# A graph layer on one core: the branch for uncovered edges, the degree products, the edge columns and the last turns change places

**Trace summary.** How to read it: one execution, slowest core, us unless ns; L and a number is a source line. 1 busy time by engine, 2 the same in 40 slices (tenths; PEclk the granted TensorE clock), 3 DMA queues, 4 the chain that set the end, 5 groups by cost and what they waited for, 6 DMA issues and landing times.

```text
span 192.2 us, 3020 instructions
## 1 busy us (share of the span) xinstructions
PE 171.7 (89%) x1131; PEld 117.3 (61%) x1132; DVE 129.5 (67%) x309; ACT 90.0 (47%) x162; POOL 7.5 (4%) x22
## 2 busy tenths in 40 slices
PE   0489879999999999999999999199999999999990
PEld 0468758765467465566767777078467474564870
DVE  3786495999583857899657663970306987596662
ACT  3257944447793649997505315202905122204050
POOL 5081000000000000000000000000000000000000
PEclk9999979999999999999999999669999999999997
DMA  5989900000070000000000000000086004031045
GB/s 182 387 256 310 354 22 0 0 0 3 2 235 0 0 3 0 0 5 0 0 3 0 0 3 0 3 3 0 0 285 251 0 0 133 3 100 35 0 122 146
DMA packets 11883, 13.69 MB, mean 71 GB/s; under 512 B 1458, under 2 KB 6748, under 8 KB 11868
## 3 DMA queue, kind: packets, MB, share of 16 engines
q1 hardware_dynamic: 10476, 12.13, 19.4%
q10 hardware_dynamic: 1072, 1.10, 1.7%
q0 software_dynamic: 320, 0.26, 0.6%
HBM read 10.92 MB, written 2.56 MB: 70 GB/s over the span
## 4 chain that ended last, share of the span: by engine, by line
PE 77%; issue 7%; DVE 4%; DMA 4%; ACT 3%; POOL 2%; POOLq 1%; DVEq 0%; ACTq 0%
PE bank L944 22%; PE bank L684 17%; PE bank L617 5%; PE bank L727 5%; PE bank L638 4%; DMA r<-in_dst,rows 4%; PE bank L708 4%; PE bank L698 4%; PE bank L661 3%; PE bank L629 3%; PE bank L672 2%; PE bank L652 2%; PE bank L975 2%; POOL r L365 1%; PE bank L992 1%
## 5 line engine op out<-in xcount | busy, mean ns | idle before, releaser
L684 PE MATMUL bank<-wc,xs 128*128 128x512 f32 (+1 forms) x80 | 38.6, 609 | 0.2 <-DVE gl L1212 0.2
L944 PE MATMUL bank<-r,gl 128*128 128x512 f16 (+1 forms) x120 | 38.2, 338 | 0.0
L944 PE MATMUL bank<-r,gh 128*128 128x512 f16 (+1 forms) x120 | 38.1, 339 | 0.0
L1075 DVE TENSOR_TENSOR ohb<-iota,bcol 128x1280 f16<-128x1280 f16 x25 | 20.4, 817 | 4.2 <-PE bank L629 4.1
L684 PEld LDWEIGHTS bank<-wc,xs 128*128 128x128 f32 (+1 forms) x80 | 13.6, 187 | 10.9 <-issue 10.9
L386 ACT ACTIVATE r<-bank 128x500 f16<-128x500 f32 x25 | 18.6, 770 | 3.0 <-PE bank L629 3.0
L617 PE MATMUL bank<-hT,r 128*128 128x256 f32 x64 | 18.0, 447 | 0.7 <-issue 0.7
L944 PEld LDWEIGHTS bank<-r,gl 128*128 128x128 f16 x120 | 11.7, 97 | 9.2
L944 PEld LDWEIGHTS bank<-r,gh 128*128 128x128 f16 x120 | 11.6, 97 | 9.1
L617 PEld LDWEIGHTS bank<-hT,r 128*128 128x128 f32 x64 | 14.3, 228 | 3.7 <-ACT hT L377 1.1
L1351 DVE SCALAR_TENSOR_TENSOR r<-bank,cinv,r 128x512 f32<-128x512 f32 (+1 forms) x12 | 7.7, 646 | 12.8 <-ACT r L576 6.8
(11 more groups left out here) (175 smaller groups left out, 271.8 us busy)
## 6 DMA issues: line engine op xcount, KB each, us to landing
xs<-in_x SPq DMA_DIRECT2D x15, 256.0 KB, 4.9
out<-xs SPq DMA_DIRECT2D x7, 256.0 KB
r<-in_L_gnn_Wq SPq DMA_DIRECT2D x1, 1024.0 KB, 7.3
r<-in_L_gnn_Wk SPq DMA_DIRECT2D x1, 1024.0 KB, 5.9
wc<-in_L_gnn_W_conv SPq DMA_DIRECT2D x1, 1024.0 KB, 8.6
wvo<-in_L_gnn_Wv SPq DMA_DIRECT2D x1, 1024.0 KB, 10.7
wvo<-in_L_gnn_Wo SPq DMA_DIRECT2D x1, 1024.0 KB, 5.3
xs<-in_x ACTq DMA_DIRECT2D x3, 256.0 KB, 4.3
```

The source lines that it names most:

```text
L684: last = nc.tensor.matmul(acc[0:n, :], xnT[:, f, i * P:i * P + n], wc[:, f, :], start=(f == 0), stop=(f == FT - 1))
L944: last = nc.tensor.matmul(acc[:, 0:cn], gg[0:n, s, f * P:(f + 1) * P], A16[0:n, s, c0:c0 + cn], start=(s == 0 and gg is gh), stop=(s == NT ...
L1075: last = V.tensor_tensor(oh[:, s0:s0 + n, :].rearrange("p s (m t) -> p s m t", t=2), iota16[:, 0:size].rearrange("p (m t) -> p m t", t=2). ...
```

**Starting point.**

| | before |
|---|---|
| time, median of 3 runs (lowest to highest) | 194.08 us (193.65 to 194.21) |
| the profiled execution's own time | 194.64 us |
| its span | 192.2 us |
| TensorE (PE) busy | 171.7 us, 89% |
| VectorE (DVE) busy | 129.5 us, 67% |
| ScalarE (ACT) busy | 90.0 us, 47% |
| GpSimd (POOL) busy | 7.5 us, 4% |
| granted TensorE clock, mean | 0.968 of full |

**Reference program.**

```python
h  = maximum(layernorm(x), 0)
xn = batchnorm(h, g1, b1)
agg = segment_sum(xn[src], dst, N);  deg = segment_sum(ones(E), dst, N)
conv = relu(agg / maximum(deg, 1)[:, None] @ W_conv + b_conv)
q, k, v = heads(h[:256] @ Wq), heads(h[:256] @ Wk), heads(h[:256] @ Wv)   # rows past 256 take the last row's output
qf, kf = phi(q), phi(k)                        # exp(t @ proj.T - |t|^2/2 - max) / 16 + 1e-6
attn = normalized(qf @ (kf.T @ v)) @ Wo
out = x + batchnorm(conv + attn + h, g2, b2)   # N = 1250, D = 512, E = 20000
```

**Modification.** The branch on the flag moves on TensorE from ahead of `heads_out` to behind it. The degrees are formed by three products of a 128 x 128 matrix of ones with `asum`, which leave the degree of each node on every partition; VectorE takes the maximum with 1 and the reciprocal. `dcol`, its ten products, the twenty spreading products and ScalarE's three copies are gone. In the first stage the second query product stands behind four turns of `h` and the constants, and `columns` behind the key product, the last turns and the first features; VectorE runs `bn_piece(0)` and `constants` ahead of `edge_values`, and ScalarE copies the columns later. In the last stage only block 0 of the third feature tile has `x` added on TensorE; blocks 1 and 2 are turned alone and VectorE adds `x`. The two halves of the last projection, `project(9, 0)` and `project(9, 1)`, stand around `attn_T(1)`. The diff, cut to its core:

```diff
 # ScalarE
             qk(0, 0)
+            store_hT(2)
+            store_hT(3)
+            store_hT(4)
+            store_hT(5)
             act.wait_ge(ln_ready, 3)
             ln_tile(6)
...
-            store_hT(2)
-            store_hT(3)
             qk(0, 1)
-            store_hT(4)
-            store_hT(5)
-            edge_columns()
             qk(1, 0)
             store_hT(6)
             store_hT(7)
             store_hT(8)
             store_hT(9)
+            edge_columns()
...
-            for c, (c0, cn) in enumerate(CHUNKS):
-                acc = landed(act, "rdeg", c)
-                act.activation(rdeg[:, c0:c0 + cn], acc[:, 0:cn], ACT.Copy).then_inc(read("rdeg", c), 1)
...
             for f in range(FT):
-                if f == FT - 1:
-                    copy_turned(f - 1, 0)
                 act.wait_ge(bn2_var, f + 1)
                 act.activation(bw2[:, 0, f:f + 1], mv2[:, f, 1:2], ACT.Sqrt, bias=epst[:, 0:1]).then_inc(bn2_std, 1)
                 if f == FT - 1:
-                    copy_turned(f - 1, 1)
+                    copy_turned(f - 1, 0)
                 act.wait_ge(st2_ready, f + 1)
 # TensorE
             qk("q", wq, 0)
-            qk("q", wq, 1)
             transpose_h(2)
             transpose_h(3)
             transpose_h(4)
             transpose_h(5)
             project_consts()
-            columns()
+            qk("q", wq, 1)
             pe.wait_ge(wk_in, 16)
             qk("k", wk, 0)
             transpose_h(6)
             transpose_h(7)
             transpose_h(8)
             transpose_h(9)
-            weight_sums()
             stored(pe, "consts")
             stored(pe, "k", 0)
             features("uk", kT, 0)
+            columns()
+            weight_sums()
             diagonal(0, 0)
...
             attention(2)
-            project(9, 0)
             count()
             attention(1)
+            count()
             attn_T(0)
-            count()
-            project(9, 1)
             attention(3)
             while counts[0] < NGRP:
                 count()
+            project(9, 0)
             attn_T(1)
-            uncovered_edges()
+            project(9, 1)
             pe.wait_ge(wo_in, 16)
             for i in range(2):
                 stored(pe, "attnT", i)
             heads_out(0)
             heads_out(1)
+            uncovered_edges()
...
+            pe.wait_ge(asum_ready, 3)
+            for c, (c0, cn) in enumerate(CHUNKS):
+                acc = pe_open(pe, "deg", c)
+                nc.tensor.matmul(acc[:, 0:cn], cone[:, :], asum[:, c0:c0 + cn], start=True, stop=True).then_inc(full("deg", c), 1)
             for i in range(NT):
                 stored(pe, "G", i)
             aggregate(0, 0)
-            acc = pe_open(pe, "dcol")
-            pe.wait_ge(asum_ready, 3)
-            for t in range(NT):
-                last = nc.tensor.matmul(acc[:, t:t + 1], asum[:, t * P:(t + 1) * P], cone[:, 0:1], start=True, stop=True)
-            last.then_inc(full("dcol"), 1)
             aggregate(0, 1)
-            pe.wait_ge(dcol_ready, 1)
-            for c in range(3):
-                acc = pe_open(pe, "rdeg", c)
-                for t in range(4 * c, min(4 * c + 4, NT)):
-                    o = (t - 4 * c) * P
-                    last = nc.tensor.matmul(acc[:, o:o + P], dcol[:, t:t + 1].to_broadcast([P, P]), ident[:, :],
-                                            start=True, stop=True)
-                last.then_inc(full("rdeg", c), 1)
             aggregate(0, 2)
...
-            turn_with_residual(FT - 2)
+            transpose_z(FT - 2, (1, 2))
+            turn_with_residual(FT - 2, 0)
             transpose_z(FT - 1)
 # VectorE
             ln_scale(2)
+            bn_piece(0)
+            constants()
             edge_values()
-            bn_piece(0)
             weight_sizes()
-            constants()
             bn_piece(1)
...
             attn_norm(2)
-            one_hots()
-            attn_norm(1)
             while groups[0] < NGRP:
                 one_hots()
+            attn_norm(1)
+            attn_norm(3)
+            source_sum(0)
+            source_sum(1)
             low_part(9)
-            attn_norm(3)
-            while groups[0] < NGRP:
-                one_hots()
-            for c in range(3):
-                source_sum(c)
+            source_sum(2)

             def last_phase(slow):
+                for c, (c0, cn) in enumerate(CHUNKS):
+                    acc = landed(dve, "deg", c)
+                    V.tensor_scalar(rdeg[:, c0:c0 + cn], acc[:, 0:cn], 1.0, None, ALU.max).then_inc(read("deg", c), 1)
+                for c in range(3):
+                    stored(dve, "deg", c)
+                link(V.reciprocal(rdeg[:, :], rdeg[:, :]))
                 stored(dve, "ha", 0)
                 stored(dve, "ha", 1)
                 V.tensor_tensor(hT[:, :, 0:NA], hT[:, :, 0:NA], haT[:, :, :], ALU.add).then_inc(r_head, 1)
-                acc = landed(dve, "dcol")
-                V.tensor_scalar(dcol[:, :], acc[:, 0:NT], 1.0, None, ALU.max).then_inc(read("dcol"), 1)
-                stored(dve, "dcol")
-                V.reciprocal(dcol[:, :], dcol[:, :]).then_inc(dcol_ready, 1)
...
                 moments(f)
+                finish(f - 1, 2)
                 scale(f)
                 dve.wait_ge(st2_ready, FT)
                 V.tensor_scalar(yT[:, f, 512:1024], yT[:, f, 512:1024], s2[:, f:f + 1], t2[:, f:f + 1],
                                 ALU.mult, ALU.add).then_inc(z_dve, 1)
-                acc = landed(dve, "zT", f - 1, 2)
-                V.tensor_copy(xs[:, 8:NT, (f - 1) * P:f * P], acc[:, 0:(NT - 8) * P].rearrange("p (t n) -> p t n", t=NT - 8)
-                              ).then_inc(read("zT", f - 1, 2), 1)
+                finish(f - 1, 1)
```

More of the change, by code:

```diff
@@ L155, in gnn_kernel @@
         t2 = sb("t2", [P, FT], F32)
-        dcol = sb("dcol", [P, NT], F32)
         mxk = sb("mxk", [P, AT, HEADS], F32)
@@ L182, in gnn_kernel @@
         V_G1, V_B1, V_G2, V_B2, V_BC = range(5)
-        order = [("first",), ("hT", 0), ("hT", 1), ("q", 0), ("q", 1), ("hT", 2), ("hT", 3), ("hT", 4), ("hT", 5),
[6 rows of a table removed]
-                 ("attn", 1), ("attnT", 0), ("attn", 3), ("attnT", 1), ("ha", 0), ("ha", 1)]
-        order_end = [("agg", 0, 0), ("dcol",), ("agg", 0, 1), ("rdeg", 0), ("rdeg", 1), ("rdeg", 2), ("agg", 0, 2)]
+        order = [("first",), ("hT", 0), ("hT", 1), ("q", 0), ("hT", 2), ("hT", 3), ("hT", 4), ("hT", 5), ("consts",),
[7 rows of a table added]
+        order_end = [("deg", c) for c in range(3)] + [("agg", 0, c) for c in range(3)]
         for f in range(1, FT - 1):
             order_end += [("agg", f, 0), ("agg", f, 1)] + [("zT", f - 1, j) for j in range(3)] + [("agg", f, 2)]
-        order_end += [("agg", FT - 1, c) for c in range(3)] + [("zT", f, j) for f in (FT - 2, FT - 1) for j in range(3)]
+        order_end += [("agg", FT - 1, c) for c in range(3)] + [("zT", FT - 2, j) for j in (1, 2, 0)]
+        order_end += [("zT", FT - 1, j) for j in range(3)]
         uses = {}
@@ L200, in gnn_kernel @@
             b = 2 + k % 6
-            if name == ("ha", 0):
-                before_ha = list(nuse)
             nuse[b] += 1
             uses[name] = (b, nuse[b])
+        before_end = list(nuse)
         for k, name in enumerate(order_end):
@@ L278, in gnn_kernel @@
         asum_ready = sem("asum_ready")
-        dcol_ready = sem("dcol_ready")
         r_head = sem("r_head")
@@ L330, in _ @@
                 c = slice(f * P, (f + 1) * P)
-                for j in range(2 if f < FT - 1 else 1):
+                for j in {FT - 2: (2, 0, 1), FT - 1: (0, 2)}.get(f, (0, 1, 2)):
                     stored(sp, "zT", f, j)
[L333 to L337, removed]
+                    if j < 2:
+                        sp.dma_start(out[512 * j:512 * (j + 1), c].rearrange("(t p) n -> p t n", p=P),
+                                     xs[:, 4 * j:4 * (j + 1), c]).then_inc(o_out, 16)
+                    else:
+                        for i in range(8, NT if f < FT - 1 else 9):
+                            sp.dma_start(out[i * P:i * P + rows_of(i), c], xs[0:rows_of(i), i, c]).then_inc(o_out, 16)
             sp.wait_ge(src_in, 16)
@@ L561, in _ @@
             store()
+            store()
             attn_copy(0)
-            store()
-            high_part(9)
             while stores[0] < NGRP:
@@ L567, in _ @@
             attn_copy(1)
+            high_part(9)
             ha_bias(0)
@@ L738, in uncovered_edges @@
                     for b in range(2, 8):
-                        pe.wait_ge(bank_read[b], before_ha[b])
+                        pe.wait_ge(bank_read[b], before_end[b])
                     with pe.Fori(0, NWS) as w:
@@ L946, in aggregate, with turn_with_residual, transpose_z @@
                 last.then_inc(full("agg", f, c), 1)
[L948 to L963, removed]
+            def turn_with_residual(f, j):
+                acc = pe_open(pe, "zT", f, j)
```

(16 more changed lines are left out.)

**Effect.** Run time went down by 6.2%.

The kernel after takes 181.91 us (median of 4 runs, 181.28 to 182.59), the kernel before 194.11 us (193.65 to 194.21): a ratio of 0.938, with a 95% interval of 0.933 to 0.943. That is 12.2 us less, where 6.6 us were forecast; the time lies outside the range given, 186.0 to 189.9 us. The profiled executions took 194.64 us (span 192.2 us) and 181.29 us (span 179.5 us).

A forecast was written before the change was run, and what follows sets the result against it. The prediction took TensorE to bound the kernel, busy 89% of the span. Its terms, 3.5 + 0.7 + 1.9 + 0.5 = 6.6 us, gave 187.5 us, with a range of 186.0 to 189.9 us.

The forecast's parts named there:

- The forecast's other terms: All gains counted outside the branch: first stage 3.5, wait before the attention's last turn 0.7, degrees 1.9, end 0.5 us.
- moving it removes none of that: Branch ahead of the output products: its 4.2 us empty stretch and slow products reappear behind them, so no gain counted.
- The first stage: TensorE's 1.9 us wait ahead of the edge columns and 1.8 us of slow key product go; 3.5 of 3.7 us counted.
- The wait of 0.7 us ahead of the last turn: TensorE's wait ahead of the attention's last turn is filled by the projection's half: 0.7 us.
- The degrees: Twenty spreading products (2.23 us) and some 0.2 us for the column go, three products (0.53 us) come: net 1.9 us.
- VectorE's reciprocal of 1,250 columns: In the degrees' new form, VectorE's reciprocal was to hide behind the first aggregation.
- The end: ScalarE's 0.60 us copy ahead of the last scaling now runs earlier: 0.5 us.
- The rival with a worse end: Later columns delay the first one-hot groups, TensorE waits, the branch's stretch grows: about 195 us; chance of slower 0.03.

**Why the time fell by twice the forecast.**

The main cause of the miss, and the largest part of the gain, is the branch. The kernel before read its flag and branched on TensorE just ahead of the output products, where TensorE had nothing left to run: 4.17 us empty, and then output products of which the first 3 us ran at a granted clock of 0.50, 8.74 us instead of 6.91. With the branch moved behind them this stretch is 5.6 us shorter in the traces (12.91 to 7.29 us), 3.8 us of it empty time and 1.8 us the clock. With the branch alone moved in the kernel before, the time fell by 3.9 us (ratio 0.980, 0.975 to 0.985); with the branch kept in place but its skipped body left out, by 5.9 us (0.970, 0.965 to 0.976). What the move alone does not give of the 5.6 us comes from the products that the change puts around it: with the branch alone moved, TensorE waited 0.9 us ahead of the output products for ScalarE's copy of the turned attention, where half of the last projection now stands, and 0.9 us instead of 0.4 stayed empty behind them. The forecast's other terms, 6.6 us, measured 7.1 us in the traces.

The step that failed is "moving it removes none of that: the same empty stretch, and the slow products after it, come behind the output products". It took the stop for time of the engine, and it is time of the sequencer that hands the engine its work. In the kernel after the flag is read at 119.6 us and the decision lasts 3.4 us, nearly as long as before (3.6 us); but products until 123.60 us had been handed over by then, and TensorE ran them meanwhile. 0.38 us stay empty, and the clock stays at 2.4 GHz. Ahead of the output products there was no such work: the sequencer was held until VectorE's last normalization (120.48 us), read the flag at 120.6 us, and the four turns that were left ended at 121.22 us. From the read of the flag to the first product behind the branch it took 4.3 to 4.9 us in every trace of a kernel with the full body, wherever the branch stood; what stayed empty is what the work in hand did not cover. In the kernel before 0.6 us were in hand and 4.2 us stayed empty. With the branch put back ahead of the output products of the kernel after, 3.2 us of work were in hand, and 1.7 us stayed empty; with the branch between the two halves of the output products, 4.25 us were, and 0.07 us stayed empty.

That the stop is the jump over the body is shown: the decision took 3.65 us with the body and 0.23 us without it. The Trainium skill describes such a jump in "Runtime: NRT & Kernel Launch", section "Instruction fetch mechanics": instructions are fetched ahead in sequence, and a taken branch out of the fetched window waits for a transfer of its target. The traces agree: in the kernel before the instruction queue moved a block within the stop, at 122.4 us, and none there without the body. The decision went on for 2.6 us behind this block, to 125.1 us, and no run shows what fills that time; that a transfer is what makes the jump long is so far an inference. In "Advanced Engine Details and Errata", section "Sequencer and Instruction Queues", the Trainium skill says that engine instructions are pushed into a queue, apart from control instructions; the 4.0 us of products that ran on after the flag was read agree with that.

The other steps, in turn:

- The first stage, forecast at 3.5 us: the traces of the kernels before and after differ by 3.7 us there, since the wait ahead of the edge columns (1.9 us) and the slow key product behind it (5.34 us against 3.56) are gone. The clock fell at the end of that wait rather than in it: it was granted in full until 26.2 us and at 0.68 in the mean of the key product. The new order alone in the kernel before was worth 2.7 us (ratio 0.988, 0.977 to 0.999), and putting the old order back in the kernel after cost 1.5 us by the ratios. The mechanism holds, but the size varies from run to run. The second key product, which stands behind this stage, started at 36.17, 36.58 and 33.57 us in three traces with the old order, and at 32.45, 32.45, 32.65 and 33.44 us in four with the new one. In the early one with the old order the edge values came 1.5 us earlier than in the kernel before, 0.8 us were waited, for another copy, and the key product took 3.65 us. How much the new order is worth on average these runs tell only roughly.
- The wait of 0.7 us ahead of the last turn is gone, as forecast. Half of the last projection also stands now where ScalarE copies the turned attention; with the branch moved alone 0.9 us were waited for that copy.
- The degrees, forecast at 1.9 us net, gave 1.7 us (2.46 to 0.73 us). VectorE's reciprocal of 1,250 columns, which was to hide behind the first aggregation, took 7.97 us and did hide, with little to spare: it ran from 126.11 to 134.08 us, the 60 products of the first feature tile from 124.70 to 135.28 us, and TensorE waited for nothing there.
- The end, forecast at 0.5 us, gave 1.0 us: ScalarE's copy no longer stands ahead of the square root and the last scaling, and the scaling starts 3.08 us after VectorE's first operation on the last chunk instead of 3.83 us. The remaining 0.2 us lie behind VectorE's last operation, where the results are stored (3.75 us to the end before, 3.5 us after).

The rival with a worse end, a later first one-hot group that TensorE waits for, did not come: no such wait is among those of the kernel after.

**What to carry to other kernels.**

Before a branch is priced, look at what the engine has in hand when its sequencer reaches it, and what it skips. Here, directly behind a wait, a jump over a long unused body left TensorE empty for 4.2 us (0.9 us of which the next products would have waited anyway) with 1.8 us of slow clock behind; with 4.0 us of products handed over ahead of it, it left 0.4 us empty. Put a branch behind a run of long products that no other engine holds up, rather than behind a wait; and look for the decision's own record, because an empty stretch that the chain calls "issue" does not tell by itself whether it travels with the instruction. Where the unused body can be made short, the stop goes by itself (3.65 to 0.23 us).

**What the runs showed of the hardware.**

VectorE's reciprocal is slow on a wide tile. In the kernel after (start us, us, engine, line, operation):

```profile
124.39 1.59 DVE L1316 TENSOR_SCALAR r<-bank 128x512 f32<-128x512 f32 x3 [2.42 <-PE bank L972]
126.11 7.97 DVE L1319 RECIPROCAL r<-r 128x1250 f32<-128x1250 f32 x1
134.11 1.23 DVE L1322 TENSOR_TENSOR hT<-hT,haT 128x1024 f32<-128x1024 f32 x1
135.25 0.75 DVE L1333 SCALAR_TENSOR_TENSOR r<-bank,cinv,r 128x512 f32<-128x512 f32 x1
```

7.97 us for 1,250 columns are 6.4 ns a column, five times the 1.3 ns of the maximum over the same columns (1.59 us in three pieces). The kernel before took 0.22 us for ten columns, where the difference can't be seen. VectorE's first operation on aggregated sums starts at 135.25 us for this reason. The Trainium skill, in "VectorE: DVE Perf Modes", section "First, the fixed hardware budget", describes the reciprocal as an iterative division with a repeat count of 8. That it takes several times as long as the maximum agrees with this; what makes it five times no run here shows.

The clock did not fall in the same way each time. Behind 4.17 us of empty TensorE it was at half for 3 us of products; behind 1.7 us, with the branch put back in the kernel after, the output products took 7.14 us, near the 6.91 us of the full clock. Behind 1.9 us of waiting for the edge values, in the kernel before, the first key product took 5.34 us, and behind 2.4 us of the same wait, with the branch alone moved, 4.91 us, where the sixteen products of the second one take 3.56 us. So the length of the empty stretch alone did not decide what the clock cost here.
